# Local attention: values through the turning bank, the next sequence's preparation in other slots, the loop turned by one slot

## The chip, the core and the metric

The kernel runs on one core of one Trainium2 chip. The metric is the device time of one execution in microseconds (us), lower is better. The engines of the core that matter here are PE (TensorE, matmuls and transposes), DVE (VectorE), ACT (ScalarE), POOL (GpSimd) and SP (which issues DMAs). Each runs its own list of instructions in order and waits on semaphores for the others. PE writes only to the eight banks of PSUM, each 128 partitions by 512 fp32; DVE and ACT read them from there.

## The reference, cut to what matters

The whole computation is four stages in sequence on 16 sequences of 256 tokens with 128 channels: a linear attention, a "local transformer" of two layers, a causal attention, and a mixture of experts. The change touches the attention half of each layer of the local transformer:

```
def _layer(x, wqkv, qs, ksc, wo, lg, lb, w1, b1, w2, b2):
    h = shift_token(x)
    q, k, v = jnp.split(h @ wqkv, 3, axis=-1)       # 8 heads of 64
    q = l2norm(q) * qs
    k = l2norm(k) * ksc
    q, k = rotary_xpos(q, k)
    o = local_attention(q, k, v)                    # windows of 64, each looks at itself and the one before
    x = x + o @ wo
    ...                                             # then the feed-forward half
for l in range(2):
    x = _layer(x, ...)
```

All of it is in fp32.

## The kernel before, in words

`local_transformer` runs, for each of the two layers, first the attention over all 16 sequences (`over_local`), then a feed-forward half that is not touched. In the attention a sequence `s` has two tiles of 128 tokens (j = 0, 1) and four pairs of heads (c = 0 to 3). A slot is one pair of one sequence. Every engine has its own function `slot` (POOL, PE, ACT, DVE) that lists its steps of that slot, and `over_local` calls it in the same order for each engine: a prologue, the four slots of sequence 0, a loop that does two sequences in one turn, the four slots of sequence 15, and a drain. The order of the steps within a slot is written out by hand, and since each engine is in order, a step that waits holds back all that is listed behind it on that engine.

The work on a pair goes through the engines like this. PE `score` (L601) makes the scores of both heads into two banks; DVE `mask` (L854) adds the mask, takes the row's extreme and writes `prob`, four instructions; ACT `exponents` (L734) takes the exponentials, four instructions; DVE `invert` (L861) inverts the sums; POOL `normalise` (L513) multiplies, two instructions; PE `turn` (L610) transposes both heads into banks 5 and 6; ACT and DVE `take_turned` (L740, L867) copy one each; PE `weigh` (L623) multiplies with the values into bank 7; ACT `take_o` (L744) copies the result out. In slot c the pairs are staggered: `score`, `mask` and `exponents` belong to pair c, `invert`, `normalise`, `turn` and `take_turned` to pair c-1, `weigh` and `take_o` to pair c-2 (for small c those of the sequence before). There is one pair of score banks, so `score` of the next pair waits until all four `mask` instructions of this one are done.

Between these steps lies the preparation of the next sequence, s+1. POOL `shift` (L492, L495) makes the shifted input `h_fea`. For each tile j, PE `project` (L560) makes q into bank 0 and k into bank 1; ACT `square` (L711) squares both; DVE `sum_squares` (L828, L830) sums by head; ACT `roots` (L716, L717) turns the sums into inverse norms; DVE `scale_k` (L835) reads bank 1 and writes `k_unit`; DVE `rotate_q` (L838, L840, three instructions) reads bank 0; POOL `rotate_k` (L502, L504, L507, four instructions) rotates k. Then PE `turn_q` (L575) and `turn_k` (L583) transpose the rotated tiles into bank 2, the turning bank, and ACT `take_q` (L721) and DVE `take_k` (L845) copy them out. The output projection `project_o` (L591) of the sequence before also goes into bank 2, and DVE `residual` (L871) reads it. The semaphores `r_filled` and `r_read` count the uses of the turning bank, and `r_place` gives each use its number: q0, k0, y, q1, k1 for a sequence in the loop, five uses. The values of the next sequence go another way: PE `values` (L567) makes both tiles into banks 0 and 1, after `rotate_q` and `scale_k` of tile 1 have freed them, and ACT `take_values` (L725) copies both in one instruction of 128x1024.

The listed order on PE is, before the change: slot 0: project 0, score, weigh, turn. Slot 1: score, weigh, turn_q 0, project 1, turn. Slot 2: score, weigh, turn_k 0, turn, project_o. Slot 3: score, values, weigh, turn_q 1, turn, turn_k 1. On DVE, slot 0: invert, mask, sum_squares 0, take_turned, scale_k 0, rotate_q 0. Slot 1: invert, mask, take_turned, sum_squares 1. Slot 2: invert, mask, scale_k 1, take_turned, take_k 0, rotate_q 1. Slot 3: invert, residual, mask, take_turned, take_k 1. On POOL `shift` is first in slot 0, and `rotate_k` is behind `normalise` in slots 1 and 2. The lists of ACT stand in the code.

Of the kernel before, what the change touches and what calls it, by code (L numbers as in the profile page):

```python
# [360 lines left out]
def over_local(eng, prologue, slot, drain, layer):  # L361

    def body(s, u, first=False, last=False):
        for c in range(LO_H // 2):
            slot(layer, s, u, c, first, last)
    prologue(layer)
    body(0, 0, first=True)
    with eng.Fori(0, SEQ // 2 - 1) as i:
        body(2 * i + 1, 1)
        body(2 * i + 2, 0)  # L370
    body(SEQ - 1, 1, last=True)
    drain(layer, SEQ - 1, 1)

def local_transformer(nc, M, dram):

    ctx = ExitStack()
    with ctx:
# [33 lines left out]
        h_ready, qk_made, v_made = sem("b_h_ready"), sem("b_qk_made"), sem("b_v_made")  # L412
        squared, summed, rooted, v_copied = sem("b_squared"), sem("b_summed"), sem("b_rooted"), sem("b_v_copied")
# [31 lines left out]
        R_USES = 5 * SEQ  # L445
# [3 lines left out]
        def r_place(l, s, use, first=False, last=False):  # L449

            order = ["q0", "k0", "q1", "k1"] if first else ["y"] if last else ["q0", "k0", "y", "q1", "k1"]
            return l * R_USES + (4 if first else s * 5 + 3) + order.index(use)

# [3 lines left out]

        def r_at_start(l, s, first):
            return l * R_USES + (4 if first else s * 5 + 3)

# [19 lines left out]
        def _(pool):  # L480
# [7 lines left out]
            def shift(l, s, u):  # L488
                pool.wait_ge(v_made, C + l * SEQ + s - 1)
                pool.wait_ge(k_rotated, C + tile(l, s, 0))  # L490
# [24 lines left out]
            def prologue(l):  # L515
                shift(l, 0, 0)
# [3 lines left out]
            def slot(l, s, u, c, first, last):  # L520
                if c == 0 and not last:
                    shift(l, s + 1, 1 - u)
                if c or not first:
                    b, _, k = earlier(s, u, c, 1)
                    normalise(l, b, k)
                if c in (1, 2) and not last:
                    rotate_k(l, s + 1, c - 1)
# [19 lines left out]
        def _(pe):  # L547
            for s in (qk_made, v_made, r_filled, scored, turned_a, turned_b, pv_made, centered, var_made, ag_made, y_made):
                pe.sem_inc(s, C)
# [3 lines left out]
            def project(l, s, u, j):  # L553
                if j == 0:
                    pe.wait_ge(h_ready, C + 2 * (l * SEQ + s) + 2)
                    pe.wait_ge(v_copied, C + l * SEQ + s)
# [6 lines left out]
            def values(l, s, u):  # L563
                pe.wait_ge(q_rotated, C + tile(l, s, 1) + 1)
                pe.wait_ge(k_unit_ready, C + tile(l, s, 1) + 1)
                for j in range(TILES):
# [1354 lines left out]
```

## Time and profile before

| | us |
|---|---|
| median of 3 runs | 2511.79 (2509.03 to 2514.69) |
| the profiled execution's own time | 2511.82 |
| its span | 2509.9 |
| attention of layer 0 (from the first score to the last slots) | 247.7 to 708.5 |
| attention of layer 1, prologue to last residual | 825.8 to 1342.0 |
| mean granted TensorE clock over the span | 0.890 of full speed |

The page gives PE as busy for 2060.8 us (82%), DVE 1315.1 (52%), ACT 1107.4 (44%), POOL 770.6 (31%). Busy shares are means over stages with different limits.
### The profile page before, as it was taken

What the parts mean: (1) busy time and instruction counts of PE and PEld (TensorE: products, weight loads), DVE (VectorE), ACT (ScalarE), POOL (GpSimd) and SP (SyncE); (2) the same over time, 40 slices, a digit from 0 to 9 for tenths busy, and PEclk for the clock granted to TensorE, in tenths of its full rate; (3) what the DMA queues carried; (4) which work ended last, traced back from release to release, by engine and by line L of the source; (5) the groups of instructions that cost most, each with busy time, mean ns of one, the idle gap of its engine ahead of it and who ended that gap; (6) DMA issues with size and microseconds to landing.
All of it is one profiled execution on the core that took longest, in us unless ns stands there. A gap on an engine that the chain in (4) does not pass through costs nothing. (4 is left out here: it accounts for less than half of the span.)

```text
span 2509.9 us, 43426 instructions
## 1 busy us (share of the span) xinstructions
PE 2060.8 (82%) x12450; PEld 1472.2 (59%) x12450; DVE 1315.1 (52%) x4660; ACT 1107.4 (44%) x3447; POOL 770.6 (31%) x985
## 2 busy tenths in 40 slices
PE   4664777777789677777778889889889879999997
PEld 3452455555543355555554367667666669898987
DVE  4773555555533345555553366666666655444444
ACT  2442444444442244444444266666666644311111
POOL 0001444444420344444442033443444430000050
PEclk8776888888889788888888999999999989999999
DMA  3000000000000000000000000000000000000000
GB/s 106 18 25 22 1 1 0 0 0 0 0 5 0 9 1 0 0 0 0 0 0 0 29 40 1 0 0 0 0 0 0 0 1 1 1 1 9 4 4 17
DMA packets 15408, 18.60 MB, mean 7 GB/s; under 512 B 1777, under 2 KB 13681, under 8 KB 14833
## 3 DMA queue, kind: packets, MB, share of 16 engines
q1 hardware_dynamic: 15344, 17.86, 2.1%
q8 instruction: 27, 0.44, 0.1%
q14 instruction: 37, 0.30, 0.0%
HBM read 15.76 MB, written 2.10 MB: 7 GB/s over the span
## 5 line engine op out<-in xcount | busy, mean ns | idle before, releaser
L513 POOL TENSOR_TENSOR b_prob<-b_prob,b_inv_sum 128x256 f32<-128x256 f32 (+1 forms) x256 | 178.7, 719 | 498.3 <-DVE b_inv_sum L861 498.3
L734 ACT ACTIVATE b_prob<-b_prob,b_neg 128x128 f32<-128x128 f32 (+1 forms) x512 | 212.8, 417 | 259.5 <-DVE b_neg L854 259.5
L1015 POOL TENSOR_TENSOR c_prob<-c_prob,c_inv_sum 128x256 f32<-128x256 f32 (+1 forms) x256 | 206.1, 826 | 355.2 <-DVE c_inv_sum L1300 355.2
L1208 ACT ACTIVATE c_prob<-c_prob,c_neg 128x128 f32<-128x128 f32 (+1 forms) x512 | 226.7, 445 | 127.0 <-DVE c_neg L1309 127.0
L854 DVE CUSTOM_DVE_ANT_0 b_prob<-banks,d_w,b_root 128x128 f32<-128x128 f32 (+1 forms) x512 | 165.3, 380 | 89.6 <-PE banks L601 85.6
L1309 DVE CUSTOM_DVE_ANT_0 c_prob<-banks,mask_c 128x128 f32<-128x128 f32 (+1 forms) x512 | 152.1, 354 | 92.7 <-PE banks L1076 92.7
L867 DVE COPY b_prob_t<-banks 128x384 f32<-128x384 f32 x128 | 71.3, 557 | 237.3 <-PE banks L610 236.7
L610 PE MATMUL banks<-ident,b_prob 128*128 128x128 f32 x768 | 127.7, 311 | 76.2 <-POOL b_prob L513 76.2
L623 PE MATMUL banks<-b_prob_t,b_v 128*64 128x256 f32 (+1 forms) x1024 | 133.5, 388 | 60.9 <-ACT b_o_fea L744 56.5
L1533 PEld LDWEIGHTS banks<-d_w,d_hid 128*128 128x128 f32 x1536 | 178.5, 192 | 3.4
L1533 PE MATMUL banks<-d_w,d_hid 128*128 128x128 f32 x1536 | 178.6, 275 | 0.0
L610 PEld LDWEIGHTS banks<-ident,b_prob 128*128 128x128 f32 x768 | 99.8, 158 | 106.3 <-POOL b_prob L513 78.5
L1580 ACT ACTIVATE d_hid<-banks 128x512 f32<-128x512 f32 x96 | 57.2, 598 | 231.9 <-PE banks L1466 231.5
L623 PEld LDWEIGHTS banks<-b_prob_t,b_v 128*64 128x64 f32 x1024 | 77.6, 155 | 132.0 <-ACT b_prob_t L740 63.1
L560 PE MATMUL banks<-b_wqkv,b_h 128*128 x256 | 133.9, 648 | 16.8 <-POOL b_h L495 11.6
L591 PE MATMUL banks<-b_o_fea,b_wo 128*128 128x256 f32 x256 | 116.8, 635 | 36.2 <-DVE b_k_fea L845 34.9
L1076 PE MATMUL banks<-c_qk 64*128 64x128 f32 (+1 forms) x1024 | 118.5, 350 | 12.6 <-DVE c_qk L1294 11.9
L1294 DVE COPY c_qk<-banks 128x512 f32<-128x512 f32 x128 | 88.4, 690 | 63.6 <-PE banks L1060 63.6
L575 PE MATMUL banks<-ident,b_rot 128*128 128x128 f32 x512 | 98.6, 356 | 27.1 <-DVE b_rot L840 27.1
L591 PEld LDWEIGHTS banks<-b_o_fea,b_wo 128*128 128x128 f32 x256 | 78.5, 321 | 64.7 <-DVE b_k_fea L845 46.1
L1464 PE MATMUL banks<-d_x_lo,d_w_hi 128*128 128x512 f32 x256 | 107.3, 419 | 9.5 <-DVE d_hid L1695 3.7
L601 PE MATMUL banks<-b_k_fea,b_q_fea 64*128 64x128 f32 (+1 forms) x1024 | 105.9, 326 | 6.7 <-DVE b_neg L854 3.3
(252 smaller groups left out, 4688.1 us busy)
## 6 DMA issues: line engine op xcount, KB each, us to landing
d_w<-in_d_w SPq DMA_DIRECT2D x2, 2048.0 KB, 10.4
x_fea<-in_x_fea SPq DMA_DIRECT2D x16, 128.0 KB, 2.1
x_tok<-in_x SPq DMA_DIRECT2D x16, 128.0 KB, 2.2
b_wqkv<-in_b_wqkv SPq DMA_DIRECT2D x1, 1536.0 KB, 7.4
d_w<-in_c_w SPq DMA_DIRECT2D x1, 1536.0 KB, 10.7
out_x<-b_wo SPq DMA_DIRECT2D x4, 256.0 KB, 2.2
out_x<-a_wkv SPq DMA_DIRECT2D x4, 256.0 KB, 2.3
b_w<-in_b_w SPq DMA_DIRECT2D x2, 341.0 KB, 3.5
```

The costliest lines, as they stand in the source:

```text
L513: nc.gpsimd.tensor_tensor(w, w, inv_sum[c % 2][:, :, j:j + 1].broadcast_to([P, 2, b - a]), ALU.mult).then_inc(weights_ready, 1)
L560: last = mm(bank(Q_BANK + part), h_fea[u][:, j * P:(j + 1) * P], M.b_wqkv[:, l, part * INNER:(part + 1) * INNER], start=True, stop=True)
L591: last = mm(bank(R_BANK)[:, 0:TOK], wo[:, c, :], o_fea[u][:, c, :], start=(c == 0), stop=(c == CH - 1))
L610: last = nc.tensor.transpose(bank(b)[:, t * P:(t + 1) * P], prob[c % 2][:, h, t * P:(t + 1) * P], M.ident[:, :])
L623: last = mm(bank(PV)[h * LO_D:(h + 1) * LO_D, at], v_tok[u][:, j, g * LO_D:(g + 1) * LO_D], prob_t[c % 2][:, h, weights], start=(j == 0), ...
L734: a(w, w, ACT.Exp, bias=neg[c % 2][:, k:k + 1], scale=-1.0, accum_out=row_sum[c % 2][:, h, j:j + 1]).then_inc(exped, 1)
L854: v.tensor_tensor_reduce(prob[c % 2][:, h, lo:hi], bank(SCORES + h)[:, a:b], M.mask_b[:, a:b], root[u][:, j, 2 * c + h:2 * c + h + 1], 3e3 ...
L1015: nc.gpsimd.tensor_tensor(w, w, inv_sum[c % 2][:, :, j:j + 1].broadcast_to([P, 2, b - a]), ALU.mult).then_inc(S["weights_ready"], 1)
L1076: last = mm(bank(SCORES + h)[:, at], qk[c % 2][rows, 0, queries], qk[c % 2][rows, 1, 0:keys], start=True, stop=True)
L1208: a(w, w, ACT.Exp, bias=neg[c % 2][:, k:k + 1], scale=-1.0, accum_out=row_sum[c % 2][:, h, j:j + 1]).then_inc(S["exped"], 1)
L1309: v.tensor_tensor_reduce(prob[c % 2][:, h, lo:hi], bank(SCORES + h)[:, lo:hi], M.mask_c[:, lo:hi], -1.0, 3e38, ALU.add, ALU.min, neg[c % 2 ...
L1533: last = mm(bank(4 + e % 2)[:, t * P:(t + 1) * P], hid[e % 2][:, k, t * P:(t + 1) * P], M.d_w2[:, e, k, :], start=(k == 0), stop=(k == KF ...
```

## The change

It does four things. `values` now makes one tile at a time into the turning bank (bank 2) in place of banks 0 and 1, tile 0 in slot 0 and tile 1 in slot 1 of the very sequence to which they belong, and `take_values` copies 128x512 twice. The turning bank so has seven uses for a sequence, in the order q1, k1, v0, q0, v1, k0, y. The semaphores `v_made` and `v_copied` go. The preparation's steps are assigned to other slots: `project` 0 of sequence s+2 goes to slot 3 of s, with `square` 0 and `shift`; `turn_q` 0 goes from slot 1 to the end of slot 0, `turn_k` 0 from slot 2 to the end of slot 1; `project_o` comes right behind `score` in slot 2; `sum_squares` 0, `rotate_q` 0 and `scale_k` 0 stand directly behind `mask` in slot 0 on DVE, and `rotate_q` 1 ahead of `take_turned` in slot 2; `take_k` and `take_q` 1 stand near the head of their slots. Since slot 3 now prepares sequence s+2, `over_local` turns the loop by one slot: a turn is slot 3 of s-1 and then slots 0 to 2 of s; the prologue also does `shift`, `project` 0 and `square` 0 of sequence 1. The flag `past` says that there is a sequence before, `ahead` that there is one to prepare (None for the very last slot).

```
--- before.py
+++ after.py
@@ -360,15 +360,21 @@
 
 def over_local(eng, prologue, slot, drain, layer):
 
-    def body(s, u, first=False, last=False):
-        for c in range(LO_H // 2):
-            slot(layer, s, u, c, first, last)
+
+    LAST = LO_H // 2 - 1
+
+    def turn_of(s, u, last=False):
+        slot(layer, s - 1, 1 - u, LAST, True, not last)
+        for c in range(LAST):
+            slot(layer, s, u, c, True, not last)
     prologue(layer)
-    body(0, 0, first=True)
+    for c in range(LAST):
+        slot(layer, 0, 0, c, False, True)
     with eng.Fori(0, SEQ // 2 - 1) as i:
-        body(2 * i + 1, 1)
-        body(2 * i + 2, 0)
-    body(SEQ - 1, 1, last=True)
+        turn_of(2 * i + 1, 1)
+        turn_of(2 * i + 2, 0)
+    turn_of(SEQ - 1, 1, last=True)
+    slot(layer, SEQ - 1, 1, LAST, True, None)
     drain(layer, SEQ - 1, 1)
...
-        R_USES = 5 * SEQ
+        R_USES = 7 * SEQ
...
-        def r_place(l, s, use, first=False, last=False):
-
-            order = ["q0", "k0", "q1", "k1"] if first else ["y"] if last else ["q0", "k0", "y", "q1", "k1"]
-            return l * R_USES + (4 if first else s * 5 + 3) + order.index(use)
+        def r_place(l, s, use, ahead=True):
+
+            order = ["q1", "k1", "v0", "q0", "v1", "k0", "y"] if ahead else ["q1", "k1", "v0", "v1", "y"]
+            if type(s) is int and s == 0:
+                return l * R_USES + 4 + ["v0", "q0", "v1", "k0"].index(use)
+            return l * R_USES + s * 7 + 1 + order.index(use)
 
         def r_before(l, use):
 
             return l * R_USES + ["q0", "k0", "q1", "k1"].index(use)
-
-        def r_at_start(l, s, first):
-            return l * R_USES + (4 if first else s * 5 + 3)
...
-            def shift(l, s, u):
-                pool.wait_ge(v_made, C + l * SEQ + s - 1)
-                pool.wait_ge(k_rotated, C + tile(l, s, 0))
+            def shift(l, s, u, v_place):
+                if v_place is not None:
+                    pool.wait_ge(r_filled, C + v_place + 1)
+                pool.wait_ge(k_rotated, C + tile(l, s, 0) - 2)
                 gate(pool, spare)
                 nc.gpsimd.tensor_copy(h_fea[u][0:64, :], M.xb[0:64, l, bass.ts(s, TOK)]).then_inc(h_ready, 1)
                 pool.wait_ge(h_ready, C + 2 * (l * SEQ + s) + 1)
...
             def prologue(l):
-                shift(l, 0, 0)
+                shift(l, 0, 0, None)
+                shift(l, 1, 1, None)
                 for j in range(TILES):
                     rotate_k(l, 0, j)
 
-            def slot(l, s, u, c, first, last):
-                if c == 0 and not last:
-                    shift(l, s + 1, 1 - u)
-                if c or not first:
+            def slot(l, s, u, c, past, ahead):
+                if c == 3 and ahead:
+                    shift(l, s + 2, u, r_place(l, s, "v1"))
+                if c or past:
                     b, _, k = earlier(s, u, c, 1)
                     normalise(l, b, k)
-                if c in (1, 2) and not last:
+                if c in (1, 2) and ahead:
                     rotate_k(l, s + 1, c - 1)
...
             def project(l, s, u, j):
                 if j == 0:
                     pe.wait_ge(h_ready, C + 2 * (l * SEQ + s) + 2)
-                    pe.wait_ge(v_copied, C + l * SEQ + s)
                 pe.wait_ge(q_rotated, C + tile(l, s, j))
                 pe.wait_ge(k_unit_ready, C + tile(l, s, j))
                 for part in range(2):
                     last = mm(bank(Q_BANK + part), h_fea[u][:, j * P:(j + 1) * P], M.b_wqkv[:, l, part * INNER:(part + 1) * INNER], start=True, stop=True)
                 last.then_inc(qk_made, 1)
 
-            def values(l, s, u):
-                pe.wait_ge(q_rotated, C + tile(l, s, 1) + 1)
-                pe.wait_ge(k_unit_ready, C + tile(l, s, 1) + 1)
-                for j in range(TILES):
-                    last = mm(bank(Q_BANK + j), h_fea[u][:, j * P:(j + 1) * P], M.b_wqkv[:, l, 2 * INNER:3 * INNER], start=True, stop=True)
-                last.then_inc(v_made, 1)
+            def values(u, l, j, place):
+                pe.wait_ge(r_read, C + place)
+                mm(bank(R_BANK), h_fea[u][:, j * P:(j + 1) * P], M.b_wqkv[:, l, 2 * INNER:3 * INNER], start=True, stop=True).then_inc(r_filled, 1)
 
...
-            def score(l, s, u, c, first):
+            def score(l, s, u, c, place):
                 if c == 0:
-                    pe.wait_ge(r_read, C + r_at_start(l, s, first))
+                    pe.wait_ge(r_read, C + place)
...
-            def weigh(l, s, u, c):
+            def weigh(l, s, u, c, v_place):
                 pair = pair_of(l, s, c)
                 pe.wait_ge(o_read, C + pair)
                 if c == 0:
-                    pe.wait_ge(v_copied, C + l * SEQ + s + 1)
+                    pe.wait_ge(r_read, C + v_place + 1)
...
-                values(l, 0, 0)
-
-            def slot(l, s, u, c, first, last):
-                at = lambda use: r_place(l, s, use, first, last)
-                if c == 0 and not last:
-                    project(l, s + 1, 1 - u, 0)
-                score(l, s, u, c, first)
-                if c == 3 and not last:
-                    values(l, s + 1, 1 - u)
-                if c > 1 or not first:
+                project(l, 1, 1, 0)
+
+            def slot(l, s, u, c, past, ahead):
+                at = lambda use: r_place(l, s + 1 if c == 3 else s, use, ahead)
+                score(l, s, u, c, at("v0") if c == 0 else None)
+                if c == 0:
+                    values(u, l, 0, at("v0"))
+                if c == 1:
+                    values(u, l, 1, at("v1"))
+                if c == 2 and past:
+                    project_o(l, s - 1, 1 - u, at("y"))
+                if c == 3 and ahead is not None:
+                    turn_q(l, s + 1, 1, at("q1"))
+                if c > 1 or past:
                     b, v, k = earlier(s, u, c, 2)
-                    weigh(l, b, v, k)
-                if c == 1 and not last:
-                    turn_q(l, s + 1, 0, at("q0"))
+                    weigh(l, b, v, k, at("v1") if c == 2 else None)
+                if c == 1 and ahead:
                     project(l, s + 1, 1 - u, 1)
-                if c == 2 and not last:
-                    turn_k(l, s + 1, 0, at("k0"))
-                if c == 3 and not last:
-                    turn_q(l, s + 1, 1, at("q1"))
-                if c or not first:
+                if c == 3 and ahead:
+                    project(l, s + 2, u, 0)
+                if c == 3 and ahead is not None:
+                    turn_k(l, s + 1, 1, at("k1"))
+                if c or past:
                     b, _, k = earlier(s, u, c, 1)
                     turn(l, b, k)
-                if c == 2 and not first:
-                    project_o(l, s - 1, 1 - u, at("y"))
-                if c == 3 and not last:
-                    turn_k(l, s + 1, 1, at("k1"))
+                if c == 0 and ahead:
+                    turn_q(l, s + 1, 0, at("q0"))
+                if c == 1 and ahead:
+                    turn_k(l, s + 1, 0, at("k0"))
 
             def drain(l, s, u):
                 turn(l, s, PAIRS - 1)
-                weigh(l, s, u, PAIRS - 2)
-                weigh(l, s, u, PAIRS - 1)
+                weigh(l, s, u, PAIRS - 2, None)
+                weigh(l, s, u, PAIRS - 1, None)
                 project_o(l, s, u, l * R_USES + R_USES - 1)
...
-            def take_values(l, s, u):
-                act.wait_ge(v_made, C + l * SEQ + s + 1)
-                a(v_tok[u][:, :, :], M.psum[:, Q_BANK:Q_BANK + 2, :], ACT.Copy).then_inc(v_copied, 1)
+            def take_values(u, j, place):
+                act.wait_ge(r_filled, C + place + 1)
+                a(v_tok[u][:, j, :], bank(R_BANK), ACT.Copy).then_inc(r_read, 1)
...
-                take_values(l, 0, 0)
-
-            def slot(l, s, u, c, first, last):
-                at = lambda use: r_place(l, s, use, first, last)
-                if c == 0 and not last:
-                    square(l, s + 1, 0)
-                if c == 2 and not last:
+                square(l, 1, 0)
+
+            def slot(l, s, u, c, past, ahead):
+                at = lambda use: r_place(l, s + 1 if c == 3 else s, use, ahead)
+                if c == 0:
+                    take_values(u, 0, at("v0"))
+                if c == 1:
+                    take_values(u, 1, at("v1"))
+                if c == 2 and ahead:
                     roots(l, s + 1, 1 - u, 1)
+                if c == 3 and ahead is not None:
+                    take_q(1 - u, 1, at("q1"))
                 exponents(l, s, c)
-                if c == 0 and not last:
+                if c == 0 and ahead:
                     roots(l, s + 1, 1 - u, 0)
-                if c == 1 and not last:
-                    take_q(1 - u, 0, at("q0"))
-                if c == 3 and not last:
-                    take_values(l, s + 1, 1 - u)
-                if c or not first:
+                if c == 1 and ahead:
+                    square(l, s + 1, 1)
+                if c or past:
                     b, _, k = earlier(s, u, c, 1)
                     take_turned(l, b, k)
-                if c == 3 and not last:
-                    take_q(1 - u, 1, at("q1"))
-                if c > 1 or not first:
+                if c == 3 and ahead:
+                    square(l, s + 2, 0)
+                if c == 0 and ahead:
+                    take_q(1 - u, 0, at("q0"))
+                if c > 1 or past:
                     b, v, k = earlier(s, u, c, 2)
                     take_o(l, b, v, k)
-                if c == 1 and not last:
-                    square(l, s + 1, 1)
...
-            def slot(l, s, u, c, first, last):
-                at = lambda use: r_place(l, s, use, first, last)
-                if c or not first:
+            def slot(l, s, u, c, past, ahead):
+                at = lambda use: r_place(l, s + 1 if c == 3 else s, use, ahead)
+                if c == 2 and ahead:
+                    take_k(1 - u, 0, at("k0"))
+                if c or past:
                     b, _, k = earlier(s, u, c, 1)
                     invert(l, b, k)
-                if c == 3 and not first:
-                    residual(l, s - 1, at("y"))
                 mask(l, s, u, c)
-                if c == 0 and not last:
+                if c == 0 and ahead:
                     sum_squares(l, s + 1, 0)
-                if c == 2 and not last:
+                    rotate_q(l, s + 1, 0)
+                    scale_k(l, s + 1, 1 - u, 0)
+                if c == 2 and ahead:
                     scale_k(l, s + 1, 1 - u, 1)
-                if c or not first:
+                    rotate_q(l, s + 1, 1)
+                if c == 3 and ahead is not None:
+                    take_k(1 - u, 1, at("k1"))
+                if c or past:
                     b, _, k = earlier(s, u, c, 1)
                     take_turned(l, b, k)
-                if c == 0 and not last:
-                    scale_k(l, s + 1, 1 - u, 0)
-                    rotate_q(l, s + 1, 0)
-                if c == 1 and not last:
+                if c == 1 and ahead:
                     sum_squares(l, s + 1, 1)
-                if c == 2 and not last:
-                    take_k(1 - u, 0, at("k0"))
-                    rotate_q(l, s + 1, 1)
-                if c == 3 and not last:
-                    take_k(1 - u, 1, at("k1"))
+                if c == 2 and past:
+                    residual(l, s - 1, at("y"))
```

## Rows read from the trace of the kernel before

**Rows 1.** Windows: us, busy us (count) of PE, PEld, DVE, ACT, POOL, then granted clock.
```profile
825.80:1342.00 516.20, 393.80 (x2112) 251.47 (x2112) 255.98 (x880) 237.39 (x785) 233.96 (x291) 0.82 0.00 1
```
**Rows 2.** Waits, 910 to 1309 us: who for whom, us, times, longest.
```profile
POOL b_prob L513 <- DVE b_inv_sum L861: 201.9, 39, 7.2
```
**Rows 3.** Timeline of DVE, the residuals: start us, duration us.
```profile
910.41 0.42 DVE L871 TENSOR_TENSOR xb<-banks,xb 128x256 f32 x1 [2.79 <-PE banks L591]
...
1309.59 0.42 DVE L871 TENSOR_TENSOR xb<-banks,xb 128x256 f32 x1 [2.83 <-PE banks L591]
...
1341.94 0.42 DVE L871 TENSOR_TENSOR xb<-banks,xb 128x256 f32<-128x256 f32 x1 [7.68 <-PE banks L591]
```
**Rows 4.** Windows within one sequence's period (the granted clock stands behind POOL).
```profile
1015.85:1019.05 3.20, 3.12 (x16) 2.49 (x17) 2.47 (x12) 1.64 (x8) 1.84 (x3) 0.50 0.00 0
1025.95:1032.60 6.65, 4.99 (x14) 3.67 (x14) 3.42 (x9) 1.92 (x8) 5.83 (x8) 0.50 0.00 0
1032.65:1046.30 13.65, 11.01 (x73) 6.46 (x72) 6.90 (x25) 7.82 (x25) 1.85 (x4) 1.00 0.00 0
```
**Rows 5.** Timeline of PE, steps while the granted clock was 0.50.
```profile
1015.93 1.55 PE L623 MATMUL banks<-b_prob_t,b_v 128*64 128x256 f32 x8 [1.93 <-ACT b_o_fea L744]
1017.41 1.90 PE L575 MATMUL banks<-ident,b_rot 128*128 128x128 f32 x8
1026.37 1.54 PE L610 MATMUL banks<-ident,b_prob 128*128 128x128 f32 x6 [2.29 <-POOL b_prob L513]
1029.16 3.76 PE L591 MATMUL banks<-b_o_fea,b_wo 128*128 128x256 f32 x8 [1.25 <-DVE b_k_fea L845]
```
**Rows 6.** Timeline of PE, steps while it was 1.00.
```profile
1033.60 1.98 PE L567 MATMUL banks<-b_wqkv,b_h 128*128 x4
1035.51 0.87 PE L623 MATMUL banks<-b_prob_t,b_v 128*64 128x256 f32 x8
1036.31 1.09 PE L575 MATMUL banks<-ident,b_rot 128*128 128x128 f32 x8
1037.24 0.82 PE L610 MATMUL banks<-ident,b_prob 128*128 128x128 f32 x6
1038.80 0.66 PE L583 MATMUL banks<-ident,b_rot 128*128 128x128 f32 x4 [0.74 <-ACT b_q_fea L721]
1039.29 1.94 PE L560 MATMUL banks<-b_wqkv,b_h 128*128 x4
1041.16 0.82 PE L601 MATMUL banks<-b_k_fea,b_q_fea 64*128 64x128 f32 x8
...
1325.65 1.89 PE L591 MATMUL banks<-b_o_fea,b_wo 128*128 128x256 f32 x8
```
**Rows 7.** Timeline of all engines, DVE behind PE's turn_k and score, and sum_squares.
```profile
1039.49 0.69 DVE L845 COPY b_k_fea<-banks 128x512 f32<-128x512 f32 x1 [0.84 <-PE banks L583]
...
1042.28 0.35 DVE L854 CUSTOM_DVE_ANT_0 b_prob<-banks,d_w,b_root 128x128 f32<-128x128 f32 x1 [2.01 <-PE banks L601]
...
1043.50 1.22 DVE L828 TENSOR_REDUCE b_ss<-b_sq 128x16 f32<-128x1024 f32 x1
```
**Rows 8.** Groups of instructions, 1002.39 to 1033.26: busy us, mean ns of one.
```profile
L504 POOL TENSOR_TENSOR b_rot<-b_k_unit,b_tables 128x256 f32<-128x256 f32 x4 | 2.8, 723 | 0.0
L502 POOL TENSOR_TENSOR b_rot<-b_k_unit,b_tables 128x512 f32<-128x512 f32 x2 | 2.5, 1272 | 0.7 <-DVE b_k_unit L835 0.7
L867 DVE COPY b_prob_t<-banks 128x384 f32<-128x384 f32 x4 | 2.2, 558 | 7.4 <-PE banks L610 7.4
L838 DVE TENSOR_TENSOR b_rot<-banks,b_tables 128x512 f32<-128x512 f32 x2 | 1.4, 680 | 0.0
L721 ACT ACTIVATE b_q_fea<-banks 128x512 f32<-128x512 f32 x2 | 1.2, 594 | 0.2 <-PE banks L575 0.2
L725 ACT ACTIVATE b_v<-banks 128x1024 f32<-128x1024 f32 x1 | 1.0, 1001 | 0.0
L495 POOL COPY b_h<-xb 64x255 f32 x2 | 0.8, 398 | 0.5 <-POOL b_h L492 0.5
```

More of the change, by code:

```diff
@@ L411, in local_transformer @@
         tables_ready, table_loaded = sem("b_tables_ready"), sem("b_table_loaded")
-        h_ready, qk_made, v_made = sem("b_h_ready"), sem("b_qk_made"), sem("b_v_made")
-        squared, summed, rooted, v_copied = sem("b_squared"), sem("b_summed"), sem("b_rooted"), sem("b_v_copied")
+        h_ready, qk_made = sem("b_h_ready"), sem("b_qk_made")
+        squared, summed, rooted = sem("b_squared"), sem("b_summed"), sem("b_rooted")
         k_unit_ready, q_rotated, k_rotated = sem("b_k_unit_ready"), sem("b_q_rotated"), sem("b_k_rotated")
@@ L547, in _ @@
         def _(pe):
-            for s in (qk_made, v_made, r_filled, scored, turned_a, turned_b, pv_made, centered, var_made, ag_made, y_made):
+            for s in (qk_made, r_filled, scored, turned_a, turned_b, pv_made, centered, var_made, ag_made, y_made):
                 pe.sem_inc(s, C)
@@ L701, in _ @@
         def _(act):
-            for s in (squared, rooted, v_copied, r_read, exped, a_read, o_read, csquared, rstd_ready, gelued):
+            for s in (squared, rooted, r_read, exped, a_read, o_read, csquared, rstd_ready, gelued):
                 act.sem_inc(s, C)
```

## The prediction

> **What bounds the kernel now.** I first asked the windows by stage, then the waits, then the starts of one step that comes once per sequence, and last the timeline of one period. The attention of layer 1 lasts 516.2 us [rows 1], and in it no engine is full: DVE works 256.0 us, ACT 237.4, POOL 234.0, and PE's records, which overlap, give 393.8 [rows 1]. So it is not an amount of work that bounds the stage but the order in which four in-order engines wait for each other. The waits agree: the longest is POOL's for the inverted sums, 201.9 us in 399 us [rows 2], and it is only the mirror of everything ahead of it. The residual comes once per sequence: 13 periods lie between its start at 910.41 and that at 1309.59, 30.71 us each [rows 3].
>
> Within a period the timeline shows two places where PE waits long and what follows. Before `weigh` at 1015.93 PE had waited 1.93 us, before `turn` at 1026.37 2.29 us, and before `project_o` at 1029.16 1.25 us [rows 5]. Behind these waits the granted clock is 0.50 (1.2 GHz) for 3.20 and for 6.65 us of the period, and 1.00 in the stretch of 13.65 us after them [rows 4]. At the low level `weigh` takes 1.55 where it takes 0.87 at the high one, `turn_q` 1.90 against 1.09, `turn` 1.54 against 0.82, `project_o` 3.76 against 1.89 [rows 5, 6]: together 0.68 + 0.81 + 0.72 + 1.87 = 4.1 us, and since each has a step of the next engine or slot waiting behind it, I count it as on the path. Freed of it the old order would have a period of 30.7 - 4.1 = 26.6 us.
>
> **The change, part by part.** I worked the new lists through for one period, all engines side by side, with durations at the high clock, until the end state agreed with the start. From one PE step's start to the next I take: two-matmul steps 1.9 (1033.60 to 1035.51), `weigh` 0.80, `turn_q` 0.85 to 0.93, `turn` 0.74, `turn_k` 0.45, `score` 0.75, `project_o` 1.83 [rows 6], the records less the drain that the next step covers. The chain that closes the period is, with `score` of slot 0 at time 0:
> Slot 0: `mask` starts 1.12 after `score` (1041.16 to 1042.28) and takes 1.22 (to 1043.50) [rows 6, 7], 2.34. `sum_squares` 0 takes 1.22 and 0.22 for its small step [rows 7], 3.78. `rotate_q` 0, which now precedes everything else on DVE, is one instruction of 0.68 [rows 8] and two of half the size, about 1.35, so 5.13. `turn_q` 0, the last PE step of the slot, starts at 5.18. PE had finished `score`, `values` 0, `weigh` and `turn` at 3.2, so it waits 2.0 us here; this is the one long PE wait of the new order, and `score` of slot 1 is queued behind it although its banks are free at 2.4.
> Slot 1: `turn_q` 0.85, 0.26 until ACT sees it, `take_q` 0.59 [rows 8]: 6.9. `values` 1 needs the turning bank back, starts at 6.95 (`score` fits in front of it) and takes half of 1.9; `weigh` 0.80, `project` 1 1.9: 10.6. DVE sees the second bank of `turn` 0.86 later, `take_turned` 0.56 [rows 8], 12.0. `sum_squares` 1: 13.5. `turn_k` 0 waits for POOL's `rotate_k` until 12.1, which does not decide.
> Slot 2: `take_k` 0 0.69 [rows 7], 14.15; `invert` and the start of `mask` 0.25, `mask` 1.22, 15.6; `scale_k` 1 0.69, 16.3. PE meanwhile does `project_o` from 14.2, `weigh`, `turn`, `score` of slot 3 until 18.3. POOL's `rotate_k` 1 is 1.27 + 2 x 0.72 + 1.27 = 4.0 [rows 8], the addition taken as the first product: 20.35.
> Slot 3: `shift` stands behind it on POOL, two copies of 0.40 with 0.25 between them [rows 8]: 21.4. `project` 0 of s+2 waits for it (PE idle 1.0) and takes 1.9: 23.35. `turn_k` 1 and `take_k` 1: 0.69 + 0.69 (1038.80 to 1039.49 and on) [rows 6, 7]: 24.75. `score` of the next slot 0 starts at 24.8.
> The loop's own turn shows in the old periods as little as 0.3 us every second one, 0.15 each. So 24.95 us at the high clock against 26.6: the new order itself is worth 1.65 us a period.
>
> The parts one by one. `values` taken out of slot 3 frees 1.9 us of PE there and adds 0.95 to each of slots 0 and 1; the first lies under DVE's work, the second is on the chain. One matmul alone was not in the trace; it lies between a quarter of the two-matmul step's records, 0.5, and the whole, 1.9, and I take the half since columns scale with it. `take_values` becomes two copies: 1.00 [rows 8] becomes 2 x 0.59 as `take_q`, which has the same shape; 0.2 more, and between 0 and 1.0 more at the bounds. The first stands ahead of the exponentials of slot 0 and delays them by some 1.5 us, under DVE's `sum_squares` and `rotate_q`, which need nothing from ACT; were DVE idle there, it would cost those 1.5. Seven uses of one bank, each a fill and a copy in turn, add up to 12.7 us by the same durations, half of the period; between 0 and one copy (0.6) of each added use is exposed, and I find one, the 0.86 from `turn_q` 0 to `values` 1, already in the chain. The new wait of `shift` for the filling of v1 comes at 7.9 and POOL arrives at 20.35: nothing; queued behind it stands only `normalise` of pair 2, which is not due before 23.8. The waits of `v_made` and `v_copied` that go cost the old order nothing that I can see. SP has its one wait on the count of uses at a layer's start, which now counts to seven per sequence; no DMA is moved. All other moves are in the chain above.
>
> **The clock.** In the rows, a PE wait of 1.93 us was followed by the low level, and one of 0.7 us (`turn_k`) was not [rows 5, 6]. The old order has three long waits and is at the low level for some 10 of 30.7 us. The new has one of 2.0 and none other above 1.05. I expect one low stretch per period, about the short one of [rows 4], 3.2 us, beginning with `turn_q` 0. In it lie `turn_q` and `score`: 0.85 and 0.75 more, 1.6 us, all on the chain. That makes 26.55, I say 26.6. The bounds are nothing (24.95) and two stretches with the second under POOL's `rotate_k` (worked through: `project_o` at 3.76 delays `residual` and `turn_q` 1, but `project` 0 waits for POOL anyway, +0.8): 27.4.
>
> **The sum.** There are 15 periods with preparation in each of two layers. 30 x (30.71 - 26.6) = 123 us. The prologue gains a `project` and loses `values`; the last sequence gets 1.9 us of `values` and two copies in its short slots, where [rows 3] has 32.4 us for the last one and the drain; I add 1 us per layer. The profiled execution took 2511.82 us, its span 2509.9, and the median of the runs is 2511.79, so the base is the same: 2511.8 - 123 + 2 = 2391 us.
>
> **The rivals.** (a) No low stretch: the period is 24.95, 30 x 5.76 = 173 less 2: 2341. For it: the one wait of 2.0 us has 3.2 us of unbroken PE work before and 1.6 after it. Against: 1.93 us was enough before. (b) Two low stretches: 27.4, 30 x 3.3 = 99 less 2: 2415. For it: PE waits about 1 us three more times, the old order slipped twice. (c) The order gains little because a wait that I have as covered is not (POOL behind `shift`, ACT's exponentials behind the value copy): at 29 to 30.5 us a period, 2460 to 2508. For it: by-hand schedules miss handoffs. Against: the handoffs used here are measured ones. (d) Slower: the low level spreads. The old rows lose 4.1 us in 10 low us, 0.4 each, so a period is 24.95 / (1 - 0.4f) with f the low share; it passes 30.71 at f = 0.47, a mean granted clock of 0.77, and at 0.60 is 32.8, 2575 us. The place is slots 1 to 3, where `project_o` and `values` no longer stand next to each other as one long dense stretch. Against: PE's work of 19 us fills 77% of the new period, more than of the old. The Trainium skill bears on this, "TensorE: Matmul & The Clock Gate", "A second HAM failure mode: psum-queue depth-cycling": a kernel whose matmul groups cycle through PSUM with short idles between them makes the clock swing between both levels, though no single idle is long. By that rule seven uses of one bank speak for (b) or (d); the trace of before agrees in that it swings in every period, 0.50 in two stretches [rows 4]. (e) The change does not do what it says: the values would be late for `weigh` of pair 0. They are copied 8 us before it; I give this nothing of its own.
>
> **How the numbers follow.** Likeliest (one low stretch) 0.44, own range 2370 to 2410; (a) 0.20; (b) 0.20; (c) 0.10; (d) 0.06. Measurements of this kernel tell a change from none at about 0.2%, 5 us. Faster: all but (d) and a tail of (c): 0.92; same 0.02; slower 0.06. The range takes in (a) and (b) and a margin for the copies and the single matmul: 2330 to 2440.
>
> **What would show it.** The starts of `residual` 26 to 27 us apart; PE's longest wait before `turn_q` 0, released by `rotate_q`; `project` 0 waiting for `shift`; granted clock of the attention 0.90 or more instead of 0.82; `take_values` at 0.6 us each. Wrong would be a longer wait elsewhere, above all PE behind `turn` for POOL, or a low share that has not fallen.

## The result, and the profile after

| | us |
|---|---|
| before | 2511.96 median (2509.03 to 2514.69, 4 runs) |
| after | 2322.25 median (2321.05 to 2328.03, 4 runs) |
| ratio | 0.9248, 95% interval 0.9237 to 0.926 |
| the profiled execution of after, its span | 2328.03, 2326.2 |

Faster by 190 us, and 8 us below the lower end of my range. The profiled execution is the slowest of the four, 184 us below that of before. The first window of the changed kernel lies over the attention of layer 1 from its prologue to its last residual, the second over twelve of its periods from one residual to another; the columns are those of [rows 1], and [rows 1, 4] are what they stand against:

```profile
733.00:1157.00 424.00, 340.76 (x2112) 211.02 (x2112) 250.63 (x880) 234.89 (x801) 235.41 (x291) 0.95 0.00 1
807.03:1101.23 294.20, 245.32 (x1588) 152.53 (x1584) 187.24 (x661) 175.64 (x601) 169.54 (x217) 1.00 0.00 0
```

A period is 294.20 / 12 = 24.52 us where it was 30.71 [rows 3], and 30 x 6.19 = 186 us is, within some us, the whole difference. DVE, ACT and POOL are about as busy as before, 251, 235 and 235 us. The granted clock of the loop is 1.00: not one low stretch lies in the twelve periods, where the old order had two in each [rows 4]. The second thing to read is PE's timeline of one period, from `score` of slot 0 to the next:

```profile
960.52 0.82 PE L604 MATMUL banks<-b_k_fea,b_q_fea 64*128 64x128 f32 x8 [0.22 <-DVE b_k_fea L853]
...
963.13 0.88 PE L613 MATMUL banks<-ident,b_prob 128*128 128x128 f32 x6
965.67 1.09 PE L578 MATMUL banks<-ident,b_rot 128*128 128x128 f32 x8 [1.67 <-DVE b_rot L848]
...
967.45 1.12 PE L571 MATMUL banks<-b_wqkv,b_h 128*128 x2
...
969.30 1.98 PE L566 MATMUL banks<-b_wqkv,b_h 128*128 x4
971.12 0.82 PE L613 MATMUL banks<-ident,b_prob 128*128 128x128 f32 x6
...
974.54 1.99 PE L594 MATMUL banks<-b_o_fea,b_wo 128*128 128x256 f32 x8 [0.88 <-DVE b_k_fea L853]
...
985.04 0.82 PE L604 MATMUL banks<-b_k_fea,b_q_fea 64*128 64x128 f32 x8 [0.22 <-DVE b_k_fea L853]
```

With `score` (L604) at 960.52 as zero, `turn_q` 0 starts at 5.15 (forecast 5.18), `values` 1 at 6.93 (6.95), `project` 1 at 8.78 (8.7), `turn` at 10.60 (10.6), `project_o` at 14.02 (14.2). PE's longest wait is where it was forecast, before `turn_q` 0 and released by `rotate_q`, 1.67 us by the record. All its steps have their durations of the high level. Of the other signs, `project` 0 waits for `shift` as forecast, 0.69 to 0.77 us, and the granted clock of the attention is 0.95, over the 0.90 that was asked; the distance of the residuals is not the 26 to 27 us that I gave, and the low share has gone altogether from the loop.

### The profile page after: what moved, and what is told of

The parts are those of the page before. It is cut to its first block and busy times, and to the rows that moved or that the text cites. A ratio compares the mean times of both kernels' runs of the same rounds, so it can differ in the third digit from the quotient of the medians.

```text
span 2326.2 us, 43486 instructions
## 1 busy us (share of the span) xinstructions
PE 1962.3 (84%) x12450; PEld 1399.3 (60%) x12450; DVE 1303.9 (56%) x4660; ACT 1102.5 (47%) x3479; POOL 774.1 (33%) x985
## 5 line engine op out<-in xcount | busy, mean ns | idle before, releaser
L578 PE MATMUL banks<-ident,b_rot 128*128 128x128 f32 x512 | 74.8, 293 | 81.8 <-DVE b_rot L848 74.0
L578 PEld LDWEIGHTS banks<-ident,b_rot 128*128 128x128 f32 x512 | 59.1, 149 | 105.0 <-issue 89.0
L613 PE MATMUL banks<-ident,b_prob 128*128 128x128 f32 x768 | 109.9, 280 | 11.6 <-POOL b_prob L519 11.6
L626 PE MATMUL banks<-b_prob_t,b_v 128*64 128x256 f32 (+1 forms) x1024 | 114.0, 344 | 1.5 <-ACT b_o_fea L750 1.3
L626 PEld LDWEIGHTS banks<-b_prob_t,b_v 128*64 128x64 f32 x1024 | 63.5, 138 | 83.1 <-issue 63.2
L604 PE MATMUL banks<-b_k_fea,b_q_fea 64*128 64x128 f32 (+1 forms) x1024 | 107.5, 329 | 6.2 <-DVE b_k_fea L853 6.2
L746 ACT ACTIVATE b_prob_t<-banks 128x384 f32<-128x384 f32 x128 | 62.6, 489 | 103.5 <-PE banks L613 103.3
L1092 PE MATMUL banks<-ident,c_prob 128*128 128x128 f32 x768 | 108.7, 279 | 2.9 <-POOL c_prob L1022 2.9
```

Source lines behind the costliest of these rows:

```text
L578: last = mm(bank(R_BANK)[:, c * P:(c + 1) * P], rot_q[j][:, w, c * P:(c + 1) * P], M.ident[:, :], is_transpose=True, start=(w == 0), stop= ...
L613: last = nc.tensor.transpose(bank(b)[:, t * P:(t + 1) * P], prob[c % 2][:, h, t * P:(t + 1) * P], M.ident[:, :])
L626: last = mm(bank(PV)[h * LO_D:(h + 1) * LO_D, at], v_tok[u][:, j, g * LO_D:(g + 1) * LO_D], prob_t[c % 2][:, h, weights], start=(j == 0), ...
```

## The experiments

Theory 1: what takes the new kernel beyond a shorter chain is the granted clock, which the old order's long PE waits brought down. Theory 2: the chain alone. Periods below are from residual to residual, the 13 of layer 1. A low stretch is a stretch in which the granted clock is 0.50.

**fill_old**, the old order with work put into PE's two long waits.

```
+            def fill(l, b):
+                for _ in range(3):
+                    mm(bank(b)[:, 0:2 * P], M.ident[:, :], M.b_wqkv[:, l, 0:2 * P], start=True, stop=True)
...
                 score(l, s, u, c, first)
+                if c == 1 and not last:
+                    fill(l, R_BANK)
...
                     turn_k(l, s + 1, 0, at("k0"))
+                    fill(l, TURN_A)
```

> The old order with PE kept at work in its two long waits: in slot 1 behind score, and in slot 2 behind turn_k 0, three matmuls of 256 columns each whose results nobody reads (1.3 us of work in waits of 1.93 and 2.29 us). Theory 1 (the low clock of the old order costs 4.1 us a period, and the new order gains it back because its waits are short): the low level goes from the loop, period 30.7 to about 26.6, time 2390 us. Theory 2 (the low level lies in the shadow of other waits; the new order gains by its chain alone): the level rises and the period stays over 29.5, time over 2475 us. If the level does not rise the run decides nothing.

2406.88 us, ratio 0.9583 (0.9567 to 0.9599). Four periods of it, same columns:

```profile
852.64:961.04 108.40, 92.42 (x580) 59.77 (x578) 63.99 (x221) 58.53 (x196) 56.16 (x73) 1.00 0.00 0
```

108.40 / 4 = 27.1 us a period at a clock of 1.00, where the old order had 30.71 with two low stretches [rows 3, 4]: six matmuls a period whose results nobody reads make the kernel 105 us faster. They end before the waits do, of which 0.41 and 0.62 us remain. The clock cost the old order 3.6 us a period; theory 2 falls. The time is above the 2390 of theory 1: from one `score` to the next, slot 2 is shorter by 2.4 us (11.24 against 8.81), nearly what its two steps gain in [rows 5, 6], 2.59, but slot 1 only by 1.1 (8.42 against 7.31) where 1.49 was counted, and `turn_q` 0 there now waits 0.32 us for `rotate_q`. One period of the 13 still has a low stretch and lasts 28.5 us. The new order is another 2.6 below 27.1.

**thin_values**, the new order with less work on PE.

```
-                mm(bank(R_BANK), ..., M.b_wqkv[:, l, 2 * INNER:3 * INNER], ...).then_inc(r_filled, 1)
+                n = INNER if j else 32
+                mm(bank(R_BANK)[:, 0:n], ..., M.b_wqkv[:, l, 2 * INNER:2 * INNER + n], ...).then_inc(r_filled, 1)
```

> The new order, but the matmul of values for tile 0 makes 32 columns in place of 512, so that most of that tile's values is left out of the computation. It is not on the chain that I worked out, so only PE's wait before turn_q 0 grows, from 1.7 to about 2.5 us by the records. Theory 1 (a wait of 1.9 us or more brings the low level, one of 1.7 does not): low stretches come back, period 24.5 to 26, time 2365 us: less work, slower. Rival (the level is kept by the density of PE's work around the wait): no low level, period 24.5 or a little less, 2310 to 2322 us.

2336.22 us, ratio 0.9309 (0.9294 to 0.9325): slower than the new kernel's 0.9237 to 0.926, with less work, though by 14 us and not by the 43 of theory 1's 2365. The wait grew to 2.05, not to 2.5, since `weigh` of slot 0 now waits 0.33 us for ACT. The wait before `turn_q` 0, and what follows it, in a first and in a third period:

```profile
818.15 1.09 PE L579 MATMUL banks<-ident,b_rot 128*128 128x128 f32 x8 [2.05 <-DVE b_rot L849]
819.16 1.29 PE L605 MATMUL banks<-b_k_fea,b_q_fea 64*128 64x128 f32 x8
820.39 2.07 PE L572 MATMUL banks<-b_wqkv,b_h 128*128 x2
...
868.79 1.09 PE L579 MATMUL banks<-ident,b_rot 128*128 128x128 f32 x8 [2.06 <-DVE b_rot L849]
869.81 0.82 PE L605 MATMUL banks<-b_k_fea,b_q_fea 64*128 64x128 f32 x8
870.57 1.13 PE L572 MATMUL banks<-b_wqkv,b_h 128*128 x2
```

The same wait, 2.05 and 2.06 us; behind the first the level falls (`values` 1, L572, takes 2.07), behind the second it holds (1.13). Five of the 13 periods last 26.0 to 26.4 us, the others 24.3 to 24.6; the mean is 25.1. So a low stretch costs 1.6 us, as I had priced it, but it does not come each time. Nor does the longer wait pick them: over the 13 periods it alternates between 2.06 and 1.97 us, and five of the seven waits of 2.06 passed without a fall while three of the six of 1.97 did not. The direction of theory 1 is borne out, a limit in the length of the wait is not.

**values_alone**, one part of the change in the old kernel.

```
+        R_USES = 7 * SEQ
...
-                if c == 3 and not last:
-                    values(l, s + 1, 1 - u)
+                if c < 2:
+                    values(u, l, c, at(f"v{c}"))
...
+                if c < 2:
+                    take_values(u, c, at(f"v{c}"))
```

> The old order of all other steps and the old loop, with one part of the change alone: values of tiles 0 and 1 through the turning bank in slots 0 and 1 of their own sequence, copied in two. Theory 1 and the hand schedule: slot 3 loses 1.9 us of PE, slot 0 gains 0.8, the copy ahead of the exponentials delays pair 0 by up to 0.9, the wait before turn in slot 2 stays at over 2 us and the low level with it: 2490 to 2530 us. If the values' place is what gives the gain: under 2420 us.

2403.61 us, ratio 0.9586 (0.9563 to 0.9609). My schedule was wrong here: I took this part for neutral and it alone gives 108 us. The timeline of PE says how a part of it comes:

```profile
1022.85 1.13 PE L563 MATMUL banks<-b_wqkv,b_h 128*128 x2
1024.13 0.87 PE L618 MATMUL banks<-b_prob_t,b_v 128*64 128x256 f32 x8
```

`values` 1 (L563) now stands in the wait of 1.93 us ahead of `weigh` [rows 5], which is gone, and with it the first low stretch. The one in slot 2 stays, though in ten of the 13 periods the level now falls only behind `turn`, which still takes 0.88, as here:

```profile
1006.58 0.88 PE L605 MATMUL banks<-ident,b_prob 128*128 128x128 f32 x6 [1.99 <-POOL b_prob L512]
1008.71 3.56 PE L586 MATMUL banks<-b_o_fea,b_wo 128*128 128x256 f32 x8 [1.25 <-DVE b_k_fea L838]
```

**values_fill**, `values_alone` with the three matmuls of `fill` behind `turn_k` 0 in slot 2.

> Values through the turning bank alone, the rest as in the old kernel, and in slot 2 behind turn_k 0 the three matmuls of 256 columns that nobody reads. Theory 1 (what this part gives, it gives by filling the wait of slot 1 with a matmul and so keeping the level): the last low stretch goes, period 27.3 to about 26, time 2365 us; so values alone is worth only about 1 us a period over the old order at the same level (27.1 with fillers). Rival (its gain is the chain's): the period stays near 27.3, 2400 us.

2371.87 us, ratio 0.9444 (0.9428 to 0.9459). Where its level is high:

```profile
830.16:932.27 102.11, 86.83 (x556) 55.14 (x554) 64.02 (x220) 58.24 (x200) 56.18 (x73) 1.00 0.00 0
```

102.11 / 4 = 25.5 us a period, so at the same level the place of the values is worth 27.1 - 25.5 = 1.6 us. From `score` to `score` slot 3 is 1.9 shorter than in fill_old and slot 1 0.6, but slot 0 is 0.9 longer (3.41 against 2.48): `values` 0 lies in no wait there. Of the 3.4 us a period that values_alone gained (30.7 to 27.3), 1.6 are thus the chain and 1.8 the clock. Five periods in mid-layer last 26.6 to 27.4, with low stretches. Here are a stretch of one of these and PE's longest kind of wait between 940 and 1090 us (us in total, times, longest):

```profile
982.00:984.00 2.00, 2.00 (x6) 1.64 (x5) 0.27 (x2) 0.00 (x0) 1.92 (x3) 0.50 0.00 0
```

```profile
PE banks L586 <- DVE b_k_fea L843: 7.5, 6, 1.2
```

None of PE's waits there is over 1.25 us, and the level fell all the same, where in the new kernel 1.67 us passed in every period; a single wait's length does not decide it.

**project_back**, the new kernel with the turned loop undone in effect.

```
-                if c == 3 and ahead:
-                    project(l, s + 2, u, 0)
...
+                if c == 0 and ahead:
+                    project(l, s + 1, 1 - u, 0)
                 score(l, s, u, c, at("v0") if c == 0 else None)
```

(`square` 0 and `shift` likewise.)

> The new kernel with project 0, square 0 and shift of the next sequence back in slot 0 (the turn of the loop undone in effect). Theory 1 by the chain: project 0 in slot 0 runs in the time in which take_k 1 is copied (1.1 us) and no longer waits for shift (0.76), so the turned loop is worth nothing or less: period 24.5 to 24.0, 2308 us, between 2295 and 2325. Rival (turning the loop takes 1.9 us of project off the way of score 0): period 26 or more, 2365 us or more.

2321.24 us, ratio 0.9245 (0.9229 to 0.926), period 24.51: the same as the new kernel. Turning the loop gives nothing. Nor does the undone form give the half microsecond that my chain had for it at most; PE's timeline shows PE held there for 0.30 to 0.38 us by `normalise` and for 0.29 by `shift`.

**oproj_last**, the new kernel with `project_o` behind `turn` in slot 2.

```
+                if c == 2 and past:
+                    project_o(l, s - 1, 1 - u, at("y"))
                 if c == 0 and ahead:
                     turn_q(l, s + 1, 0, at("q0"))
```

(and taken from its place ahead of `weigh`.)

> The new kernel with project_o of slot 2 back behind turn instead of ahead of weigh. By the chain residual and with it turn_q 1 come 0.4 to 0.6 us later, and PE waits some 1.7 us for normalise ahead of turn, where project_o now covers it. Without a low stretch: period 24.5 to 25.0, 2337 us. With one per period, as thin_values had in 5 of 13: up to 2380 us. If project_o's place is free: 2322 us.

2325.46 us, ratio 0.9256 (0.923 to 0.9281), periods 24.4 and 24.6: no difference that can be told. Its place is free on the chain. PE's wait before `turn` is 1.66 us, as expected, and one period, of 26.3 us, has a low stretch that begins with it, which the new kernel has in none:

```profile
1072.31 1.53 PE L613 MATMUL banks<-ident,b_prob 128*128 128x128 f32 x6 [1.66 <-POOL b_prob L519]
```

**rotate_late**, the new kernel with DVE's old order in slot 0.

```
                     sum_squares(l, s + 1, 0)
-                    rotate_q(l, s + 1, 0)
-                    scale_k(l, s + 1, 1 - u, 0)
...                                               # take_turned
+                if c == 0 and ahead:
+                    scale_k(l, s + 1, 1 - u, 0)
+                    rotate_q(l, s + 1, 0)
```

> The new kernel with DVE's old order in slot 0: sum_squares 0, take_turned, scale_k 0 and last rotate_q 0. rotate_q 0, and turn_q 0 behind it, come 1.2 us later (0.56 + 0.69), so at the high level the period is 24.5 + 1.2 = 25.7; PE's wait before turn_q 0 grows from 1.67 to about 2.9 us. Theory 1 (a long wait brings the low level): a low stretch in each period, 1.0 to 1.6 us more, period 26.7 to 27.3, 2390 to 2410 us. If the level stays high: 25.7, 2360 us. If DVE's order is not on the chain: 2322 us.

2420.88 us, ratio 0.9627 (0.9609 to 0.9645): 99 us slower than the new kernel for two calls in another place. PE, one period:

```profile
1006.67 1.84 PE L578 MATMUL banks<-ident,b_rot 128*128 128x128 f32 x8 [3.23 <-DVE b_rot L848]
1008.44 1.44 PE L604 MATMUL banks<-b_k_fea,b_q_fea 64*128 64x128 f32 x8
```

A wait of 3.23 us where 2.9 was expected, and a low stretch in each of the 13 periods, which last 27.6 to 29.0 us. That is 11 us above the range of theory 1; the next run shows the chain alone to be 0.3 us a period longer than I had it, and the two longest periods, 28.7 and 29.0, have low stretches twice as long as the others.

**rotate_late_fill**, the same with the three matmuls in that wait.

```
                 if c == 0 and ahead:
+                    pe.wait_ge(r_read, C + at("q0"))
+                    for _ in range(3):
+                        mm(bank(R_BANK)[:, 0:2 * P], M.ident[:, :], M.b_wqkv[:, l, 0:2 * P], start=True, stop=True)
                     turn_q(l, s + 1, 0, at("q0"))
```

> rotate_late with three matmuls of 256 columns that nobody reads (1.3 us) put into PE's wait before turn_q 0. The chain is the same and only PE's idle time is shorter, about 1.5 us. Theory 1: no low level, period 25.7, 2360 us: more PE work, faster than rotate_late by 30 us or more. Rival (the level has no part in it): the same time as rotate_late.

2391.26 us, ratio 0.9514 (0.9492 to 0.9535): faster than rotate_late by 30 us with more work. Its periods are 25.9 to 26.1 where the level holds and 27.3 to 27.9 in six of 13: the late `rotate_q` 0 and `scale_k` 0 cost 26.0 - 24.5 = 1.5 us of chain, and a low stretch 1.6 on top of it. It is not the 2360 us that I expected: the level still falls in six of the 13 periods, though the wait that remains is 1.85 us in all of them. The rival, the same time as rotate_late, falls.

**shift_ahead**, the new kernel with POOL's `rotate_k` 1 moved behind `shift`.

```
-                if c in (1, 2) and ahead:
-                    rotate_k(l, s + 1, c - 1)
+                if c == 1 and ahead:
+                    rotate_k(l, s + 1, 0)
...
+                if c == 3 and ahead is not None:      # behind shift, ahead of normalise
+                    rotate_k(l, s + 1, 1)
```

> The new order with POOL's shift of s+2 ahead of rotate_k 1 of s+1 instead of behind it. By the chain (rotate_k, shift, project 0, turn_k 1, take_k 1, score) PE's wait of 0.76 us before project 0 goes: period 24.5 to 23.8, time 2300 us. If POOL is not on the chain: 2322. If rotate_k, now 0.5 us later, takes the chain over: 2307 to 2315.

2298.56 us, ratio 0.9153 (0.9138 to 0.9168), period 23.77. PE's wait for `shift`, 0.69 to 0.77 us in the new kernel, was on the chain with all of its length: 24.52 - 23.77 = 0.75.

**reordered**, the chain shortened at each point that the schedule names (DVE's part):

```
-                if c or past:
+                if c > 1 or (c == 0 and past):
                     b, _, k = earlier(s, u, c, 1)
                     invert(l, b, k)
                 mask(l, s, u, c)
                 if c == 0 and ahead:
+                    rotate_q(l, s + 1, 0)          # with a wait for squared, since square reads the same bank
                     sum_squares(l, s + 1, 0)
-                    rotate_q(l, s + 1, 0)
+                if c == 0:
+                    invert(l, s, 0)
+                if c == 0 and ahead:
                     scale_k(l, s + 1, 1 - u, 0)
+                if c == 1 and ahead:
+                    sum_squares(l, s + 1, 1)
```

> shift_ahead and the chain shortened further: DVE does rotate_q 0 directly behind mask and ahead of sum_squares 0 (it does not need the sums), inverts pair 0 in slot 0, sum_squares 1 ahead of take_turned, residual ahead of take_turned; ACT takes q 0 ahead of the roots and squares tile 1 ahead of the exponentials; PE does project 1 ahead of weigh in slot 1. By the chain turn_q 0 starts 1.4 us earlier, mask of slot 2 1.7, and the period falls from 23.8 to 21.5 to 22.5: 2230 to 2260 us. If something not on my chain takes over at once: 2298 us, and over 2298 if one of the moved steps now holds up its engine.

2247.52 us, ratio 0.8936 (0.8914 to 0.8959): 75 us faster than the new kernel, of which shift_ahead, contained in it, is 24, and within the 2230 to 2260 expected. Twelve periods:

```profile
758.44:1020.57 262.13, 246.40 (x1586) 151.45 (x1585) 188.58 (x662) 174.19 (x600) 169.55 (x217) 1.00 0.00 0
```

21.84 us each. PE's records now fill 94% of them, and PE's longest wait is 0.60 us, before `turn_k` 0:

```profile
862.95 0.65 PE L588 MATMUL banks<-ident,b_rot 128*128 128x128 f32 x4 [0.60 <-POOL b_rot L513]
```

## Why the prediction was wrong

The time, 2322, lies below the range of 2330 to 2440; I gave its case, rival (a), 0.20.

- **The chain was right, and a little long.** 24.95 was forecast at the high level, 24.52 measured. The steps agree to 0.1 us as far as `turn` of slot 1. Then `mask` of slot 2 starts on DVE at 13.97 against 14.4, since DVE's records overlap by more than I took off for them:

```profile
974.49 0.32 DVE L862 CUSTOM_DVE_ANT_0 b_prob<-banks,d_w,b_root 128x128 f32<-128x128 f32 x1
```

  Of that 0.3 us is left at the next `score`, which starts at 24.52 against 24.8; the rest is the 0.15 that I had added for the loop's own turn, of which the periods, 24.45 and 24.58 in turn, show at most half. Together 30 x 0.43 = 13 us.
- **The step that failed is the one on the clock**: "I expect one low stretch per period ... 1.6 us, all on the chain". It was sized rightly, 1.6 us by thin_values and rotate_late_fill, but its number per period is 0, not 1: 30 x 1.6 = 48 us. These two make 61 of the 69 us between 2391 and 2322; of the rest 6 is the profiled execution's being above the median of its runs, and 1.5 the rounding of 26.55 to 26.6. I took the wait of 1.93 us in [rows 5] for the cause, and compared it with one of 2.0 us that I had counted between dispatch times. Counted so, the new wait is 1.8; by the measure of the rows, from the record's end, it is 1.67. The experiments show more: no length of one wait decides. 2.06 was passed without a fall in thin_values and 1.97 was not, 1.66 fell once in oproj_last, and values_fill fell with none above 1.25. In values_alone each of the 13 waits of 2.0 went with a fall, but in ten of them it came only behind the following wait of 1.25. So that the new order stays at the high level altogether was not to be read from its longest wait; what does decide stays open.
- **The worth of the clock in the old order**: 4.1 us forecast, 3.6 by fill_old. That of the order 1.65 forecast, 2.6 measured. The split was mis-sized, because I had set the old order at the high level to 26.6 by subtraction, and it is 27.1, and the new one to 24.95. The subtraction took every low step as wholly on the path, and in slot 1 it is not. This did not touch the sum, which went from 30.71 to the new period directly.
- **Which part does it.** At the high level: the values' place 1.6 us a period (27.1 to 25.5), all the rest 1.0 (25.5 to 24.5), of which the turned loop and `project_o`'s place give nothing. Put back in the new kernel to where they were, `rotate_q` 0 and `scale_k` 0 cost 1.5 at the high level, more than the 1.0, so these parts don't add up one by one: `turn_q` 0 in slot 0 needs the early rotation. Neither was tried in the old order. I had called `values` in slot 0 hidden and in slot 1 on the chain. In the new order slot 0 hides it (thin_values, without most of it, has the same 24.5 where the level holds). In the old order it lengthens slot 0, and in slot 1 it fills the very wait that I blamed for the clock; that is the larger half of values_alone's 108 us.
- **The rivals.** (b) and (d), for which I cited the Trainium skill, "TensorE: Matmul & The Clock Gate", "A second HAM failure mode: psum-queue depth-cycling", did not come: seven uses of one bank with short idles between them, and the granted clock is 1.00 over twelve periods. values_fill, with the same seven uses, is nearer to what the Trainium skill states there, a clock that swings where PE idles briefly between groups of matmuls: waits of up to 1.25 us went with a fall in five periods, and with none in the other eight. (c) fell too: no wait was missed.

## What to carry to other kernels

Where engines wait for each other, work out one period by hand from the trace's durations and intervals: it gave the starts to within half a microsecond, named the steps worth moving, and moving them gave another 75 us. Independent matmul work belongs into PE's longest waits: where it ended before the wait did, the low stretches went from two a period to one in 13 periods (fill_old), and from 13 to 6 (rotate_late_fill); price a low stretch (here 1.6 us) and give its appearance a chance, not a yes or no. Compare waits only when they are measured the same way.

## What the runs showed of the hardware

Less work can be slower and more work faster: cutting one matmul of 512 columns a period to 32 cost 14 us, and six matmuls with no use saved 105. The low level comes in the same code behind the same wait in some periods of layer 1 and not in others, 5 of 13 in thin_values and 6 of 13 in rotate_late_fill. It can begin while PE still waits: in the old loop the second window of [rows 4] is at 0.50 from 1025.95 on, and `turn` starts at 1026.37 [rows 5]. In the old loop it came in the same two places of every period, and the periods alternate between 30.57 and 30.86 us through both layers; whether the loop was held at that length by the clock was not tried.
